# Where the rows for nobody are kept in SBUF, and a ring of four batches instead of three

## The edit

`pad` becomes a view of the first bytes of one new SBUF tensor `late`, which also holds the ring `xg` and the ring `s_in`; both are first written long after the rows for nobody have been copied to DRAM. The wait for `pad_in` ahead of the split goes; SP keeps its own wait for it. `rows` and `slot` hold four batches (RB = 4), with four semaphores `sc`, so `keep_rows` and `place` of batch m wait for batch m-4. The order of the instructions on each engine stays.

```diff
-RB = 3
+RB = 4
...
-        pad = w_hi[:, :, :].rearrange("p e n -> p (e n)")[:, 0:PADS * ROW1].bitcast(F32).rearrange(
-            "p (e n) -> p e n", n=ROW1)
...
-        xg = sb("xg", [P, XRING, YAT + D])
+        late = sb("late", [P, XRING * (YAT + D) + TAIL * TPC * D])
+        xg = late[:, 0:XRING * (YAT + D)].rearrange("p (u n) -> p u n", u=XRING)
+        s_in = late[:, XRING * (YAT + D):].rearrange("p (n j d) -> p n j d", n=TAIL, j=TPC)
+
+        pad = late[:, 0:PADS * ROW1].rearrange("p (e n) -> p e n", n=ROW1)
...
-        s_in = sb("s_in", [P, TAIL, TPC, D])
...
-            pool.wait_ge(pad_in, 3 * 16)
             pool.wait_ge(e_in, 2 * 16)
             for e in range(E):
                 pool.tensor_copy(w_hi[:, e, :], w01[:, e, :]).then_inc(e_hi, 1)
```

## What the kernel has to compute

```python
x = x + attention(ln_over_channels(x))       # windows of 8x8 pixels, one head, biases, softmax
t = tokens(x)
gate = ln_over_tokens_channels(t) @ wg       # 16 experts
top_vals, top_idx = top_k(gate, 2)           # two experts for a token
w = softmax(top_vals)
for e in range(16):                          # D=128, M=256
    h = silu(t_n @ w0[e]) * (t_n @ w1[e])
    out += dense_w[:, e] * (h @ wo[e])
x = t + out
```

## Where the time went without the edit

| what | us |
|---|---|
| median of 3 runs | 579.06 (578.62 to 585.24) |
| the profiled execution, its own time | 584.08 |
| its span | 582.3 |
| PE busy in the span | 446.8 |
| DVE busy | 306.6 |
| POOL busy | 263.3 |
| ACT busy | 256.4 |

### Its profile

How to read it: one execution, slowest core, us unless ns; L and a number is a source line. 1 busy time by engine, 2 the same in 40 slices (tenths; PEclk the granted TensorE clock), 3 DMA queues, 4 the chain that set the end, 5 groups by cost and what they waited for, 6 DMA issues and landing times.

```text
span 582.3 us, 11315 instructions
## 1 busy us (share of the span) xinstructions
PE 446.8 (77%) x2860; PEld 353.1 (61%) x2860; DVE 306.6 (53%) x1097; ACT 256.4 (44%) x762; POOL 263.3 (45%) x318
## 2 busy tenths in 40 slices
PE   4899930679698794109899999995899898999655
PEld 3588820567576574007677777774677677777533
DVE  1467880229465576204666665653466565666434
ACT  2477640036364440104555555553455555555300
POOL 4000079872441525722555555554255555555500
PEclk9899975569795975557999999999799999999965
DMA  7999960010000101243555544432434434444188
GB/s 277 349 232 163 146 213 1 29 47 11 29 28 11 39 7 37 58 94 104 138 160 150 154 119 116 118 111 74 128 115 114 121 98 126 122 111 115 42 268 308
DMA packets 62275, 68.21 MB, mean 117 GB/s; under 512 B 7556, under 2 KB 52488, under 8 KB 61912
## 3 DMA queue, kind: packets, MB, share of 16 engines
q1 hardware_dynamic: 51248, 43.13, 31.5%
q0 software_dynamic: 8368, 20.03, 10.0%
q10 hardware_dynamic: 2600, 4.33, 2.0%
HBM read 37.03 MB, written 36.65 MB: 127 GB/s over the span
## 4 chain that ended last, share of the span: by engine, by line
PE 53%; DMA 11%; SPq 9%; POOL 9%; issue 7%; another core or an unknown queue 4%; ACT 4%; DVE 3%; POOLq 0%; ACTq 0%; DVEq 0%
PE bank L618 9%; PE bank L611 7%; PE bank L619 6%; DMA nobody_second<-w_hi 6%; PE bank L605 5%; PE bank L602 5%; PE bank L603 5%; POOL w L359 3%; DMA s_in<-token_sums 3%; PE bank L610 3%; ACT hT L770 3%; PE bank L595 3%; POOL rows_first L386 3%; PE bank L499 2%
## 5 line engine op out<-in xcount | busy, mean ns | idle before, releaser
L1038 DVE SCALAR_TENSOR_TENSOR hid<-bank,xg,sil 128x256 f32<-128x256 f32 x158 | 76.4, 484 | 66.2 <-ACT sil L764 41.3
L394 POOL DMA_INDIRECT rows_second<-xg x79 | 76.5, 968 | 75.9 <-DVE xg L1047 58.9
L398 POOL DMA_INDIRECT token_sums<-xg x79 | 76.4, 967 | 70.8 <-DVE xg L1049 53.2
L764 ACT ACTIVATE sil<-bank,xg 128x256 f32<-128x256 f32 x158 | 75.5, 478 | 41.3 <-PE bank L605 30.5
L770 ACT COPY hT<-bank 128x256 f32<-128x256 f32 x158 | 58.8, 372 | 79.0 <-PE bank L611 55.4
L618 PEld LDWEIGHTS bank<-w_sb,hT 128*128 128x128 f32 x316 | 48.3, 189 | 66.5 <-issue 66.1
L618 PE MATMUL bank<-w_sb,hT 128*128 x316 | 68.9, 300 | 21.0 <-ACT hT L770 16.9
L386 POOL DMA_INDIRECT rows_first<-rows,slot x64 | 63.7, 995 | 46.3 <-ACT rows L664 24.2
L1032 DVE TENSOR_TENSOR x_lo<-bank,x_hi 128x128 fp32r<-128x128 f32 x158 | 46.0, 291 | 60.6 <-ACT x_hi L759 53.2
L602 PE MATMUL bank<-w_hi,x_hi 128*128 x158 | 77.5, 491 | 0.0
L605 PE MATMUL bank<-w_hi,x_lo 128*128 x158 | 64.0, 405 | 0.0
(11 more groups left out here) (146 smaller groups left out, 842.5 us busy)
## 6 DMA issues: line engine op xcount, KB each, us to landing
xg<-rows_second SPq DMA_DIRECT2D x79, 129.5 KB
xg<-rows_first SPq DMA_DIRECT2D x79, 66.5 KB
w<-in_L_ffn_w SPq DMA_DIRECT2D x2, 2048.0 KB, 21.1
s_in<-token_sums SPq DMA_DIRECT2D x16, 256.0 KB, 4.3
out<-x_sb ACTq DMA_DIRECT2D x16, 256.0 KB, 3.8
rows_second<-nobody_second SPq DMA_DIRECT2D x16, 129.5 KB
nobody_first<-w_hi SPq DMA_DIRECT2D x1, 2061.5 KB, 20.4
x_sb<-in_x SPq DMA_DIRECT2D x1, 2048.0 KB, 12.4
```

The source lines that it names most:

```text
L394: pool.indirect_dma_start(out=xs2_dram, out_offset=bass.IndirectOffsetOnAxis(ap=xg[:, u, 0:1].bitcast(I32), axis=0), in_=xg[:, u, XAT:XAT ...
L398: pool.indirect_dma_start(out=s_dram, out_offset=bass.IndirectOffsetOnAxis(ap=xg[:, u, TOK:TOK + 1].bitcast(I32), axis=0), in_=xg[:, u, YA ...
L1038: dve.scalar_tensor_tensor(out=hid[:, t % 2, :], in0=bank[2 + t % 2][:, M:2 * M], scalar=xg[:, t % XRING, RS:RS + 1], in1=sil[:, t % 2, :] ...
```

## Forecast, written ahead of the run

Bound by POOL's split waiting for padding copies, leaving PE idle 29.6 us, then by stalls beside scatters. Profiled 584.1 - 18.7 = 565.4, less 5.0 to the median: 561 us; own range 553 to 569, 8 in 10: 545 to 573.

## Measured

The edit saved 3.3% of the run time.

The changed kernel takes 560.31 us (median of 4 runs, 558.59 to 565.78) where the kernel before takes 578.96 us: a ratio of 0.967, 95% interval 0.963 to 0.971. Forecast were 561 us, in a range of 545 to 573. The profiled execution took 561.25 us, with a span of 559.5 us against 582.3.

What follows compares the result with a forecast made beforehand.

Steps and rivals of the forecast that it cites:

- The wait goes, POOL is on time: POOL's weight split waits for the weight load alone, ends at 60.6 us instead of 106.0; PE's 29.6 us wait goes.
- X: Delay of everything behind the split because it runs beside attention and blocks DVE: 8.2 us, with 4 to 16 as bounds.
- Its two terms: Per period beside the split: DVE gets 11 x 0.38 = 4.2 us more, and slack absorbs 1.2 us.
- the rivals in which a low clock adds to X or stays: PE's clock falls beside the split: X 15 to 20 us, 567 to 572 us, chance 0.20; stays low: 614 us, 0.05.
- the row's 0.38: Extra us for each DVE instruction with two SBUF inputs beside the split, read from 15 instructions in the trace before.
- The first scatter at 74.8, then 24.4 us a batch: POOL's scatters start at 74.8 us and keep the old tempo, batch 5 at 196.8 us against 215.5: gain 18.7 us.
- the rival in which they vanish: DVE's stalls beside scatter bursts disappear once POOL is on time: pairs of periods 16.4 us, time 521 us, chance 0.08.
- a term that was put at nothing: The first scatter burst shares the DMA engines with the end of the padding copies: cost nothing, 0 to 3 us.
- The ring at 0 us: The fourth buffer of the ring of batches is worth 0, at most 5 us if the first burst lands late.
- The tail as a block: Everything behind batch 5, with the first tile and the experts' stage, moves forward as a block with the same work.
- the 5.0 us offset: The median of the runs lies 5.0 us under the profiled execution; subtracted from 565.4 us to give 560.4.
- the tempo: Spacing of the batches' first scatters in the attention stage: 24.4 us, with 23.5 to 25.5 as range.

Runs made afterwards that it cites:

- the run with memsets: The changed kernel with the split's 32 POOL instructions made memsets of the same tiles, leaving out the weights' values: 549.90 us, ratio 0.957 to the kernel before.
- 35 pauses of half a microsecond: The changed kernel with a waited-for POOL memset behind each of the first seven scatters of batches 0 to 4: 524.13 us, ratio 0.905 to the kernel before.

## Review

### Why the prediction was right

**The wait goes, POOL is on time.** Forecast: the split from 30.1 to 60.6 us. Measured: 29.18 to 60.21 us; the load landed 1 us earlier in this execution, and the split took 0.5 us more: a few of POOL's own instructions were 0.1 to 0.2 us longer.

**X = 8.2 us for the split beside attention.** Shown twice, 9.96 + 12.73 + 9.85 us where three clean periods take 24.5, and 8.0 us by the run with memsets over four periods. The working was right in the mean and rough in its parts: the periods are 10, 12.7 and 9.9 us, not 11.2 each, and the last is beside the split only in part. Its two terms can be read too. DVE is busy for 12.1 us more in the three periods than in the same three with memsets (29.4 to 17.3 us), against 2.7 x 4.2 = 11.4 us in the working, and of that 4.1 us are absorbed, 1.4 us a period against 1.2. PE's granted clock fell to 0.89 to 0.90 beside the split and came back to 1.00 behind it, so the rivals in which a low clock adds to X or stays did not come about. The working by the Trainium skill's rule ("SBUF — State Buffer", Who interferes with whom), an estimated 0.51 us for each instruction with two inputs, gave 11 us; the measured 8.0 lies with the row's 0.38. DVE's lines above show why: the instructions right behind a blocked one run at their own 0.15 to 0.17 us.

**The first scatter at 74.8, then 24.4 us a batch.** Measured 74.20 and 24.1 us. That the stalls would stay as they were was an argument from four places of the trace (ACT had a fifth, 3.8 us beside batch 5); the runs show it was the right reading, and that the rival in which they vanish needs a change of the scatters' spacing. One reading of the DMA was short: beside the first burst falls not only the end of the padding copies but SP's next two, 1.0 and 1.9 MB from `nobody_first` and `nobody_second`, started at 75.7 us, and the DMA share of that window is 0.77 instead of 0.12. Batch 1 follows batch 0 in 25.0 us where the later ones take 23.9 on average. That is about 1 us in a term that was put at nothing, with 0 to 3 as its bounds; that the copies are its cause is not shown.

**The ring at 0 us.** Shown within 1%: 1.004 with it alone, and without it in the changed kernel no wait of ACT for a scatter and 561.83 us.

**The tail as a block.** The first tile moved 21.4 us, batch 5 by 20.6 us, where 18.7 were forecast.

**The size.** In the profiled executions the gain is 22.8 us against 18.7; in the medians 18.65. The executions profiled before and after lie 5.1 and 0.9 us over their medians, so 4.2 us of the 22.8 are between executions. The sum carried the 5.0 us offset over to the changed kernel, where it was not: the median came out right because the gain in the profile was larger by about as much. A part of the precision is luck. The forecast's own range of 553 to 569 us is narrower than its terms: with X and the tempo both at their ends, the sum gives 552 to 574 us. The measured time lies in either.

### What to carry to other kernels

A buffer borrowed for its idle bytes makes its next writer wait for the borrower's last reader; here the loop had everything else that it needed at 30 us and started at 75 us. When such a wait goes, price the work that now runs beside others by the stretch where the trace already shows both at once: 15 instructions in 9 us gave the whole term. And a stall with no named releaser that comes with one kind of work is worth a run of its own: 35 pauses of half a microsecond gained nearly twice what the change did (0.967 for the change, 0.905 with the pauses on top).

### What the runs showed of the hardware

**Dense indirect DMAs of POOL hold up other engines' waits.** Eight scatters of 128 rows of 532 bytes, most of them 1.27 us apart, leave a stall beside nearly every burst of the attention stage: before and after the change 4.6 to 6.6 us on DVE and 3.8 us on ACT beside batch 5, in the other runs with this spacing from 3.8 us. Most stalls end 1.3 to 1.6 us behind the last scatter, some already about its end (before the change one, with the ring of three two). At 1.41 to 1.45 us apart the stall is 1.7 to 2.5 us on DVE; at 1.80 us, or in fours with a pause, there is none. In every place the instruction that starts late, on DVE or ACT, waits for a semaphore that PE raises. PE itself runs on until it needs the late one. In the changed kernel beside batch 0 (timeline, all engines):

```profile
79.01 0.73 PE L469 MATMUL bank<-k_sb,q_sb 128*64 128x64 f32 x16
...
81.56 0.48 DVE L960 SCALAR_TENSOR_TENSOR x_sb<-bank,bvo,x_sb 128x256 f32<-128x256 f32 x1 [2.81 <-remote]
82.10 0.71 PE L511 MATMUL bank<-less_mean,x_sb 128*128 128x128 f32 x4 [1.72 <-issue]
...
85.87 0.42 DVE L966 TENSOR_REDUCE smax<-bank 128x4 f32<-128x256 f32 x1 [3.82 <-remote]
```

DVE's line 966 reads what line 469 wrote by 79.74 us and starts at 85.87. In the other direction nothing is late here: PE's line 511 starts at 82.10 us, 0.06 us behind the end of DVE's line 960, in the middle of the burst. What is full or held back stays open: no run here tells a late signal of PE from another cause. The experts' stage has small cases too, 0.3 to 2.0 us each in the traces before and after, for example 2.0 us on ACT at 481.8 us before the change, behind three scatters 1.27 us apart.

**A memset on POOL costs DVE nothing** (5.94 us busy in a period with 15 memsets and in one without), while a cast or a subtraction of the same tile blocks a DVE instruction with two SBUF inputs that meets it, until it ends: the 0.17 us became 0.6 and 1.2 us. Those right behind the blocked one get through.
